# Attention slot in quarters, Newton's steps on GpSimd, and 38 loads issued by ScalarE

## The chip, the cores and the metric

One core of one Trainium2 chip. The metric is the time of one execution on the device in microseconds, as a median of runs.

## The reference, cut to what is computed

A cross attention of 16 heads of width 8 over 64 batches (128 queries, 120 keys, width 128), and then a mixture of 8 experts with the two best of each token:

```python
x = x + xattn(layernorm(x), ctx, ctx, mask, Wq, bq, Wk, bk, Wv, bv, Wo, bo)
x = x + ffn(layernorm(x), Wr, W1, b1, W2, b2)
# xattn: softmax(q k^T / sqrt(8), masked) v, 16 heads, times Wo
# ffn: probs = softmax(x Wr^T); the two largest of 8 weigh y_e = gelu(x W1_e + b1_e) W2_e + b2_e
```

## The kernel before

All instructions are written by hand, engine by engine; every engine has a `slot(n)` and runs it for n from -4 to 35. A wait on a semaphore stops the engine's own queue, and nothing behind it is issued. The scheduling is the order of the calls in those five functions.

The 64 batches make 32 chunks of two. In slot n an engine works on several chunks at once: chunk n is weighed by the softmax, chunk n+3 is normalised and projected, chunk n-1 goes through the output projection, chunks n-2 and n-3 are routed to experts. The names:

- PE (TensorE): `turn_chunk`, `project` (chunk n+3: queries and keys, L1172, L1173); `by_query` (scores by query, for the maxima alone, L1223); `by_key` (scores by key, for the softmax, L1235); `weigh` (L1250); `turn_heads`, `turn_on`, `project_out` (L1201, L1207, L1211); `turn_maxima` (L1261, once a slot); `turn_rows`, `logits`, `earlier` (router, and the ranking of tokens by expert).
- ACT (ScalarE): `exponential` (L1001, eight a slot), the copies out of PSUM, `high` (the high half of a projection, L1016), `norm_x` (L1047), `norm_rows` (L1057).
- DVE (VectorE): `best` (maxima, L682), `minus_max` (L689, L691), `low` (L671), `moments`, `gather` (mean and variance), `newton` (four steps that refine the inverse root: L735, L738, L745, L748), `route`, `position`, `choose` (routing).
- POOL (GpSimd): `root` (L553, L555: variance to the power -1/2), `add_bias`, copies, splitting of raw expert weights, and `scatter` (an indirect DMA of 128 rows, L544, four a chunk).
- SP (SyncE): nothing but DMAs. `spread` copies the projected halves from `comp` into `dense` (hi: L291, L293; lo: L295, L297); `key_blocks` (L307) and `query_blocks` (L323) copy them block by block into `kb` and `qb`; `mask_rows` (L313) writes a row of `kb`; `maxima` (L331) writes two rows of `qb` from `negm`, once the four query blocks have landed (`qblk`) and `minus_max` is done (`nm_split`). `key_blocks` waits until all four spreads have landed (`dn_in`). `by_key(n, 0)` waits for the landing of the maxima (`mrow`).

A projected value is held as the sum of two parts of lower precision (high and low), and the scores of a block are one product over 32 partitions that hold high, low, mask and maximum rows. After the slots come 40 expert tiles, whose rows are read from `xd`, and a last pass that adds the two expert results.

Of the kernel before, what the change touches and what calls it, by code (L numbers as in the profile page):

```python
# [46 lines left out]
def moe_attention(nc, x, ctx, mask, maskT, Wq, Wk, bqk, Wv, bv, Wo, bo, Wr, W1, b12, W2, out):  # L47
# [18 lines left out]
    EARLY = 3  # L66
# [9 lines left out]
    with ExitStack() as st:  # L76
# [43 lines left out]
        yy = sb("yy", [P, 4])  # L120
        shift = sb("shift", [P, 4])
        vyy = sb("vyy", [P, 4])
# [84 lines left out]
        st_done, ag_done, ve_done, root_done, nt_done, lnx_done, ln2_done, dve_chain = (  # L207
            sem(k) for k in ("st_done", "ag_done", "ve_done", "root_done", "nt_done", "lnx_done", "ln2_done", "dve_chain"))
# [3 lines left out]
        dn_in, qblk, kblk, mrow = two("dn_in"), two("qblk"), two("kblk"), two("mrow")  # L212
# [6 lines left out]
        top_max, top_sub, top_exp, top_chain, routed = (sem(k) for k in ("top_max", "top_sub", "top_exp", "top_chain", "routed"))  # L219
# [55 lines left out]
        def _(sp):  # L275
# [7 lines left out]
            def spread(c):  # L283
# [9 lines left out]
                sp.dma_start(d[2::4, :, N2:NK].bitcast(F32), comp[:, N2:NK].bitcast(F32)).then_inc(dn_in[c % 2], 16)  # L293
                sp.wait_ge(lo_done, 2 * c + 1)
# [4 lines left out]
            def key_blocks(c):  # L299

                if c < 2:
                    sp.wait_ge(kb_zero, c + 1)
                else:
                    sp.wait_ge(w_full, 8 * (c - 1))
                sp.wait_ge(dn_in[c % 2], 64 * (c // 2 + 1))
                for j in range(J):
                    sp.dma_start(kb[c % 2][R * j:R * j + R, j, :, :].bitcast(F32),  # L307
                                 dense[c % ND][R * j:R * j + R, :, N2:NK].bitcast(F32)).then_inc(kblk[c % 2], 16)

            def mask_rows(c):  # L310

                sp.wait_ge(kblk[c % 2], 64 * (c // 2 + 1))
# [35 lines left out]
            def slot(n):  # L348
                if chunk(n + 1):
                    query_blocks(n + 1)  # L350
                if n == -2:
                    sp.wait_ge(mask_dram, 16)
                if chunk(n + 2):
                    mask_rows(n + 2)
                if n == -3:
                    load_x(3)
                    load_ctx(1)
                if n == -2:
# [5 lines left out]
                if n >= -1 and n % 4 == 3 and n + 9 < NCH:  # L364
                    load_x(XGROUP[n + 9])
                if n >= -1 and n % 2 == 1 and n + 5 < NCH:
                    if n + 5 >= 2 * NC:
                        sp.wait_ge(v_full, n + 5 - 2 * NC + 2)
                    load_ctx((n + 5) // 2)
                if n + 1 in WUNITS:  # L370
                    u = WUNITS[n + 1]
                    if u >= 2:
                        sp.wait_ge(wsplit, 2 * u - 2)
                    sp.dma_start(hid[:, u % 2, :], (W1, W2)[u % 2][u // 2]).then_inc(wraw_in[u % 2], 16)
                if chunk(n + 3):
                    spread(n + 3)
# [29 lines left out]
            def step(t, n):  # L406
# [16 lines left out]
                if n == -1:  # L423
# [3 lines left out]
                    routed_to(NCH - 1 - EARLY)  # L427
# [67 lines left out]
        def _(pool):  # L495
# [52 lines left out]
            def root(n):  # L548
                i = n + 4
                pool.wait_ge(ag_done, i + 1)  # L550
                if i:
                    pool.wait_ge(nt_done, 4 * i)
                g.tensor_scalar(ve[:, :], mv[:, :, 1], 1.0, EPS, ALU.mult, ALU.add).then_inc(ve_done, 1)  # L553
                pool.wait_ge(ve_done, i + 1)
                g.tensor_tensor(ys[0][:, :], ve[:, :], minus_half[:, :], ALU.pow).then_inc(root_done, 1)  # L555
# [4 lines left out]

            def slot(n):
                if chunk(n - 4):
                    scatter(n - 4, (1,) if chunk(n - 1) else (1, 2, 3) if n < NCH + 3 else ())
                if n <= NCH + 1:
                    root(n)
                if n == -4:
                    pads(1)
# [4 lines left out]
                if chunk(n - 4) and chunk(n - 1):  # L572
                    scatter(n - 4, (2,))
                if chunk(n):
                    if n == 0:
                        pool.wait_ge(bo_done, 2)
                    add_bias(n)
                if chunk(n - 4) and chunk(n - 1):
                    scatter(n - 4, (3,))
                if n in WUNITS:  # L580
                    u = WUNITS[n]
                    e, w = divmod(u, 2)
                    pool.wait_ge(wraw_in[w], 16 * (e + 1))
                    if e >= 1:
                        pool.wait_ge(wsave[w], 16 * e)
                    g.tensor_scalar(wsp[:, 0, w, :], hid[:, w, :], 1.0, 0.0, ALU.mult, ALU.add).then_inc(wsplit, 1)
                    pool.wait_ge(wsplit, 2 * u + 1)
                    g.tensor_tensor(wsp[:, 1, w, :], hid[:, w, :], wsp[:, 0, w, :], ALU.subtract).then_inc(wsplit, 1)
                if chunk(n - 2):

                    r = n - 2
                    pool.wait_ge(ln2_done, r + 1)
                    rw = rows[r % 4]
                    g.tensor_scalar(rw[:, :, 1, 0:D], rw[:, :, 0, 0:D], 1.0, 0.0, ALU.mult, ALU.add).then_inc(rows2, 1)
# [861 lines left out]
```

## Time and profile before

| | us |
|---|---|
| median of 3 runs | 823.78 |
| lowest, highest | 822.21, 831.1 |
| the profiled execution's own time | 827.98 |
| its span | 826.2 |
| TensorE busy | 651.4 (79%) |
| VectorE busy | 602.0 (73%) |
| ScalarE busy | 533.2 (65%) |
| GpSimd busy | 451.5 (55%) |
| mean granted clock of TensorE | 0.921 |

The span goes from the first to the last instruction. DMA issues aren't counted as busy, so SyncE has no share here; its queue is read from the timeline. The matmuls' ends are modelled, so the share of TensorE is rough.

### The profile page before, as it was taken

What the parts mean: (1) busy time and instruction counts of PE and PEld (TensorE: products, weight loads), DVE (VectorE), ACT (ScalarE), POOL (GpSimd) and SP (SyncE); (2) the same over time, 40 slices, a digit from 0 to 9 for tenths busy, and PEclk for the clock granted to TensorE, in tenths of its full rate; (3) what the DMA queues carried; (4) which work ended last, traced back from release to release, by engine and by line L of the source; (5) the groups of instructions that cost most, each with busy time, mean ns of one, the idle gap of its engine ahead of it and who ended that gap; (6) DMA issues with size and microseconds to landing.
All of it is one profiled execution on the core that took longest, in us unless ns stands there. A gap on an engine that the chain in (4) does not pass through costs nothing.

```text
span 826.2 us, 18138 instructions
## 1 busy us (share of the span) xinstructions
PE 651.4 (79%) x4964; PEld 484.8 (59%) x4964; DVE 602.0 (73%) x1965; ACT 533.2 (65%) x1060; POOL 451.5 (55%) x664
## 2 busy tenths in 40 slices
PE   2567988888888888888888872799999999999500
PEld 1245656565555665556566552588888888888400
DVE  6557788888788777887888855467777777777446
ACT  3347666667666566666766652678888888888300
POOL 7122265646555554654565666247776777677710
PEclk9879999999999799998999975889999999999855
DMA  4666766776576556666666526587777777775079
GB/s 133 175 169 189 215 197 166 224 201 207 148 207 213 158 187 206 181 181 193 197 155 191 135 72 183 196 268 250 252 244 242 244 246 244 238 239 187 9 249 360
DMA packets 118904, 164.23 MB, mean 199 GB/s; under 512 B 22479, under 2 KB 77286, under 8 KB 118823
## 3 DMA queue, kind: packets, MB, share of 16 engines
q1 hardware_dynamic: 107143, 141.87, 57.4%
q0 software_dynamic: 9088, 17.07, 6.1%
q10 hardware_dynamic: 2592, 4.33, 1.4%
q8 instruction: 36, 0.59, 0.3%
q14 instruction: 45, 0.37, 0.1%
HBM read 73.07 MB, written 33.92 MB: 129 GB/s over the span
## 4 chain that ended last, share of the span: by engine, by line
PE 41%; DVE 16%; issue 13%; ACT 12%; DMA 7%; POOL 6%; SPq 4%; POOLq 0%; ACTq 0%; DVEq 0%
ACT pt L1001 6%; PE bank L1382 4%; PE bank L1399 4%; PE bank L1397 4%; PE bank L1385 4%; PE bank L1383 4%; PE bank L1398 4%; POOL y L555 3%; PE bank L1235 3%; DMA qb<-yd 3%; DMA qb<-negm 3%; PE bank L1250 2%; DVE comp L671 2%; DVE mx L682 2%; PE bank L1281 2%
## 5 line engine op out<-in xcount | busy, mean ns | idle before, releaser
L1001 ACT ACTIVATE pt<-bank,mcol 120x512 f32<-120x512 f32 x256 | 172.8, 687 | 65.3 <-PE bank L1235 64.6
L625 POOL DMA_INDIRECT yd<-vs,idt x156 | 164.8, 1056 | 87.7 <-DVE vs L953 49.2
L682 DVE TENSOR_REDUCE mx<-bank 128x4 f32<-128x480 f32 x256 | 165.6, 651 | 53.3 <-PE bank L1223 52.2
L544 POOL DMA_INDIRECT xd<-rows,posi x128 | 129.8, 1014 | 103.7 <-DVE posi L805 75.8
L939 DVE TENSOR_TENSOR qb<-hid,qb 128x512 fp32r<-128x512 f32 x156 | 109.7, 703 | 72.5 <-ACT hid L1125 71.3
L1235 PE MATMUL bank<-qb,dense 128*120 128x512 f32 x256 | 131.2, 514 | 12.6 <-DMA qb<-negm 6.4
L1122 ACT ACTIVATE qb<-bank,btile 128x512 fp32r<-128x512 f32 x156 | 107.7, 690 | 36.4 <-PE bank L1399 28.8
L1223 PE MATMUL bank<-kb,dense 128*128 128x480 f32 x256 | 105.7, 415 | 15.8 <-DMA kb<-maskd 9.2
L1125 ACT ACTIVATE hid<-bank,btile 128x512 f32<-128x512 f32 x156 | 106.5, 683 | 0.0
L1250 PE MATMUL bank<-pt,vs 120*32 120x128 f32 x2048 | 74.4, 290 | 0.0
L1250 PEld LDWEIGHTS bank<-pt,vs 120*32 120x32 f32 x2048 | 56.0, 116 | 24.9 <-issue 17.3
L1223 PEld LDWEIGHTS bank<-kb,dense 128*128 128x128 f32 x256 | 52.1, 204 | 23.3 <-issue 18.9
L1235 PEld LDWEIGHTS bank<-qb,dense 128*120 128x120 f32 x256 | 49.0, 192 | 26.9 <-ACT pt L1001 13.1
L1047 ACT ACTIVATE xn<-xres,shift,y 128x128 f32<-128x128 f32 x64 | 28.1, 486 | 53.2 <-DVE shift L748 47.2
L1211 PE MATMUL bank<-wraw,onT 128*128 128x128 f32 x128 | 32.1, 333 | 37.1 <-ACT onT L1039 36.9
L553 POOL TENSOR_SCALAR ve<-mv 128x4 f32<-128x4 f32 x38 | 7.2, 191 | 95.8 <-DVE mv L725 88.3
L1211 PEld LDWEIGHTS bank<-wraw,onT 128*128 128x128 f32 x128 | 19.5, 192 | 63.1 <-ACT onT L1039 63.1
L1016 ACT ACTIVATE comp<-bank,bias_qk 128x256 fp32r<-128x256 f32 x32 | 15.2, 474 | 50.6 <-PE bank L1173 50.6
L1201 PE MATMUL bank<-ident,ots 128*128 128x128 f32 x256 | 42.5, 291 | 1.0 <-ACT ots L1033 0.5
L555 POOL TENSOR_TENSOR y<-ve,minus_half 128x4 f32<-128x4 f32 x38 | 39.5, 1040 | 3.2
L1033 ACT ACTIVATE ots<-bank 128x512 f32<-128x512 f32 x64 | 38.1, 595 | 1.4 <-PE bank L1250 1.4
L973 DVE TENSOR_TENSOR xres<-qb,xres 128x512 f32 x32 | 22.0, 692 | 21.4 <-DMA qb<-yd 20.8
(167 smaller groups left out, 1578.8 us busy)
## 6 DMA issues: line engine op xcount, KB each, us to landing
kb<-wd SPq DMA_DIRECT2D x40, 512.0 KB, 5.1
qb<-wd SPq DMA_DIRECT2D x38, 512.0 KB, 5.1
qb<-dense SPq DMA_DIRECT2D x128, 128.0 KB
dense<-comp SPq DMA_DIRECT2D x64, 248.0 KB
kb<-dense SPq DMA_DIRECT2D x128, 120.0 KB
rows<-xd SPq DMA_DIRECT2D x39, 264.0 KB, 2.7
wd<-wsp SPq DMA_DIRECT2D x16, 512.0 KB, 4.2
qb<-yd SPq DMA_DIRECT2D x16, 512.0 KB, 5.9
```

Of the source, the lines that this page charges most:

```text
L544: g.indirect_dma_start(xd, bass.IndirectOffsetOnAxis(ap=posi[r % 4][:, bk:bk + 1], axis=0), rows[r % 4][:, bk // 2, bk % 2, :], None, boun ...
L555: g.tensor_tensor(ys[0][:, :], ve[:, :], minus_half[:, :], ALU.pow).then_inc(root_done, 1)
L625: g.indirect_dma_start(yd, bass.IndirectOffsetOnAxis(ap=idt[k][:, j:j + 1], axis=0), yrow[p.parity][:, j, :], None, bounds_check=2 * NTOK ...
L682: v.tensor_reduce(mx[c % 2][:, :, gg, b], wide[m % 2][:, 0:J * KL].rearrange("p (j k) -> p j k", j=J), op=ALU.max, axis=AX.X).then_inc(w_f ...
L939: v.tensor_tensor(hhl[:, 1, c, :], hid[:, c % 2, :], hhl[:, 0, c, :], ALU.subtract).then_inc(h_lo, 1)
L1001: a.activation(pt[i % NP][:].rearrange("p j q -> p (j q)"), scores[t % 2][0:KL, :], ACT.Exp, bias=mcol[:, 2 * c + t // G:2 * c + t // G + ...
L1122: a.activation(hhl[:, 0, c, :], bank[c][:, :], ACT.Gelu, bias=bias).then_inc(h_hi, 1)
L1125: a.activation(hid[:, c % 2, :], bank[c][:, :], ACT.Gelu, bias=bias).then_inc(h_val, 1)
L1211: t_.matmul(small[1][:, 0:D], onT[:, :], wraw[:, 3, :], start=True, stop=True).then_inc(wo_full, 1)
L1223: t_.matmul(wide[m % 2][:, 0:J * KL].rearrange("p (j k) -> p j k", j=J), dense[c % ND][:, g, b * S:(b + 1) * S], kb[c % 2][:, :, g, b * KL ...
L1235: t_.matmul(scores[t % 2][0:KL, :].rearrange("p (j q) -> p j q", j=J), dense[c % ND][:, g, N2 + b * KL:N2 + (b + 1) * KL], qb[c % 2][:, :, ...
L1250: last = t_.matmul(heads[R * j:R * j + R, g * S:(g + 1) * S], vs[c % 2][:, b, G * g + j, :], pt[(4 * w + g) % NP][:, j, :], start=True, st ...
```

## The change

The order of every engine's slot is written anew, in four quarters (a blank line ends one). Newton's steps go from VectorE to the end of `root` on GpSimd; the loads of x, context and raw weights are issued by ScalarE after `take_x`; SyncE's `spread` is cut into a high and a low half with the maxima between them, and `mask_rows` follows its own key blocks and waits for the first of them alone (`kfirst`). The maxima are transposed into another PSUM bank (`small[1]`), whose users now wait for each other. Routing starts one slot later (`EARLY` is 4).

```diff
@@ SyncE
             def mask_rows(c):
-                sp.wait_ge(kblk[c % 2], 64 * (c // 2 + 1))
+                if c == 0:
+                    sp.wait_ge(mask_dram, 16)
+                sp.wait_ge(kfirst[c % 2], 16 * (c // 2 + 1))
...
-                if chunk(n + 2):
-                    mask_rows(n + 2)
...
-                if n >= -1 and n % 4 == 3 and n + 9 < NCH:
-                    load_x(XGROUP[n + 9])
...
                 if chunk(n + 3):
-                    spread(n + 3)
+                    spread_high(n + 3)
+                if chunk(n + 1):
+                    maxima(n + 1)
+                if chunk(n + 3):
+                    spread_low(n + 3)
                 if n - 1 in WUNITS:
...
-                if chunk(n + 1):
-                    maxima(n + 1)
                 if chunk(n + 3):
                     key_blocks(n + 3)
+                    mask_rows(n + 3)
@@ GpSimd
             def root(n):
                 i = n + 4
                 pool.wait_ge(ag_done, i + 1)
...
+                g.tensor_scalar(ve[:, :], mv[:, :, 1], 1.0, EPS, ALU.mult, ALU.add).then_inc(ln_chain, 1)
+                pool.wait_ge(ln_chain, 6 * i + 1)
+                g.tensor_tensor(ys[0][:, :], ve[:, :], minus_half[:, :], ALU.pow).then_inc(ln_chain, 1)
+                pool.wait_ge(ln_chain, 6 * i + 2)
+                g.tensor_tensor(yy[0][:, :], ve[:, :], ys[0][:, :], ALU.mult).then_inc(ln_chain, 1)
+                pool.wait_ge(ln_chain, 6 * i + 3)
+                g.tensor_tensor(yy[1][:, :], yy[0][:, :], ys[0][:, :], ALU.mult).then_inc(ln_chain, 1)
+                pool.wait_ge(ln_chain, 6 * i + 4)
+                g.tensor_scalar(yy[2][:, :], yy[1][:, :], 0.5, -1.5, ALU.mult, ALU.add).then_inc(ln_chain, 1)
+                pool.wait_ge(ln_chain, 6 * i + 5)
+                g.tensor_tensor(neg[:, :], yy[2][:, :], ys[0][:, :], ALU.mult).then_inc(ln_chain, 1)
...
+                g.tensor_scalar(ys[1][:, :], neg[:, :], -1.0, 0.0, ALU.mult, ALU.add)
+                g.tensor_tensor(shift[:, :], mv[:, :, 0], neg[:, :], ALU.mult).then_inc(nt_done, 1)
@@ VectorE
-            def newton(n, k):
...
             def slot(n):
+                if chunk(n - 1):
+                    normalise(2 * n - 2)
+                if chunk(n - 2):
+                    residual(2 * n - 3)
+                route(n - 4, 0)
                 best(n + 1, 4)
+                route(n - 4, 1)
+                best(n + 1, 5)
+                route(n - 4, 2)
+                moments(n)
+                route(n - 4, 3)
+                gather(n)
+
+                position(n - 4, 0)
+                best(n + 1, 6)
+                best(n + 1, 7)
+                position(n - 4, 1)
+                route(n - 4, 4)
+                if chunk(n - 1):
+                    normalise(2 * n - 1)
+                if chunk(n + 1):
+                    minus_max(n + 1)
+                if chunk(n + 3):
+                    low(n + 3)
...
@@ ScalarE
+            def loads(n):
...
+                if n >= -1 and n % 2 == 1 and n + 5 < NCH:
+                    if n + 5 >= 2 * NC:
+                        act.wait_ge(v_full, n + 5 - 2 * NC + 2)
+                    load_ctx((n + 5) // 2)
+                if n + 1 in WUNITS:
+                    u = WUNITS[n + 1]
+                    if u >= 2:
+                        act.wait_ge(wsplit, 2 * u - 2)
+                    act.dma_start(hid[:, u % 2, :], (W1, W2)[u % 2][u // 2]).then_inc(wraw_in[u % 2], 16)
...
                 if chunk(n + 3):
                     take_x(n + 3)
+                loads(n)
+
+                exponential(n, 2)
+                exponential(n, 3)
...
@@ TensorE
             def slot(n):
                 by_key(n, 0)
+                by_key(n, 1)
+                if chunk(n - 2):
+                    project_out(2 * n - 3)
                 by_query(n + 1, 4)
+                by_query(n + 1, 5)
+                if chunk(n - 1):
+                    weigh(2 * n - 1)
...
+                if chunk(n - 3):
+                    turn_rows(n - 3)
                 if chunk(n + 3):
                     turn_chunk(n + 3)
+                if chunk(n - 4):
+                    earlier(n - 4)
+
+                by_key(n, 2)
+                by_key(n, 3)
+                by_query(n + 1, 6)
+                by_query(n + 1, 7)
...
+                by_key(n, 4)
+                by_key(n, 5)
                 if chunk(n + 1):
                     turn_maxima(n + 1)
+                by_query(n + 2, 0)
                 by_query(n + 2, 1)
                 if chunk(n):
                     weigh(2 * n)
+                if chunk(n - 1):
+                    project_out(2 * n - 2)
+                if chunk(n + 1):
+                    values(n + 1)
...
```

SyncE's queue in an odd slot in the middle of the program, before. `kb<-dense` are key blocks, `qb<-dense` query blocks, `kb<-maskd` the mask row, `dense<-comp` spreads, `qb<-negm` maxima, `wd<-wsp` the save of a split weight:

```order
L307 DMA kb<-dense 32x4x240 x4
L323 DMA qb<-dense 32x4x256 x4
L313 DMA kb<-maskd 1x16x240
L281 DMA ctxr<-in_ctx 128x480
L374 DMA hid<-in_W 128x512
L291 DMA dense<-comp 32x4x256
L293 DMA dense<-comp 32x4x240
L295 DMA dense<-comp 32x4x496
L297 DMA dense<-comp 32x4x496
L380 DMA wd<-wsp 256x1x512
L331 DMA qb<-negm 1x32x128 x2
```

The same place of SyncE's queue in the changed kernel:

```order
L312 DMA kb<-dense 32x4x240 x4
L320 DMA kb<-maskd 1x16x240
L330 DMA qb<-dense 32x4x256 x4
L292 DMA dense<-comp 32x4x256
L294 DMA dense<-comp 32x4x240
L338 DMA qb<-negm 1x32x128 x2
L300 DMA dense<-comp 32x4x496
L302 DMA dense<-comp 32x4x496
L373 DMA wd<-wsp 256x1x512
```

The mask row stands right behind its key blocks, the two loads are gone, and the maxima stand between the high and the low spreads instead of behind the save.

TensorE in the same slot before, from `turn_chunk` to the next chunk's `turn_on`; `pt,vs` is `weigh`, `xT` and `ctxr` by `wraw` the projection:

```order
L1154 MATMUL bank<-ident,xn 128x128 x2
L1235 MATMUL bank<-qb,dense 120x512
L1223 MATMUL bank<-kb,dense 128x480
L1250 MATMUL bank<-pt,vs 32x128 x16
L1172 MATMUL bank<-xT,wraw 128x256
L1173 MATMUL bank<-ctxr,wraw 128x240
L1235 MATMUL bank<-qb,dense 120x512
L1223 MATMUL bank<-kb,dense 128x480
L1207 MATMUL bank<-ident,on 128x128
```

And in the changed kernel from `turn_chunk` to `turn_maxima`; `taken,tri` to `taken,ones` is `earlier`:

```order
L1185 MATMUL bank<-ident,xn 128x128 x2
L1329 MATMUL bank<-taken,tri 128x8
L1330 MATMUL bank<-before,ones 128x8
L1329 MATMUL bank<-taken,tri 128x8
L1330 MATMUL bank<-before,ones 128x8
L1332 MATMUL bank<-taken,ones 128x8
L1271 MATMUL bank<-qb,dense 120x512 x2
L1259 MATMUL bank<-kb,dense 128x480 x2
L1239 MATMUL bank<-ident,on 128x128
L1199 MATMUL bank<-xT,wraw 128x256
L1200 MATMUL bank<-ctxr,wraw 128x240
```

The scores come two and two, the projection stands a quarter behind the transposition that it needs, and the ranking stands ahead of by_key 2 and 3; before, it stood near the end of the slot.

GpSimd's layer normalisation before, with the instruction behind it:

```order
L553 TENSOR_SCALAR ve<-mv 128x4
L555 TENSOR_TENSOR y<-ve,minus_half 128x4
L544 DMA xd<-rows,posi 70144x132
```

The same in the changed kernel:

```order
L544 TENSOR_SCALAR ve<-mv 128x4
L546 TENSOR_TENSOR y<-ve,minus_half 128x4
L548 TENSOR_TENSOR yy<-ve,y 128x4
L550 TENSOR_TENSOR yy<-yy,y 128x4
L552 TENSOR_SCALAR yy<-yy 128x4
L554 TENSOR_TENSOR neg<-yy,y 128x4
L560 TENSOR_SCALAR y<-neg 128x4
L561 TENSOR_TENSOR shift<-mv,neg 128x4
```

Six instructions follow the power where a scatter stood; VectorE's four steps are gone.

## Rows read from the trace of the kernel before

**Rows 1.** Busy by stretch: us, PE, PEld, DVE, ACT, POOL (x), clock, DMA share, GB/s.

```profile
43.60:441.60 398.00, 331.99 (x3180) 230.63 (x3180) 320.57 (x1328) 263.03 (x604) 203.54 (x314) 0.96 0.66 190
487.10:536.10 49.00, 25.59 (x149) 19.83 (x146) 25.11 (x125) 21.50 (x42) 21.98 (x33) 0.67 0.52 166
```

**Rows 2.** L1261 from 36 to 442 us: duration ns min/median/max, first and last start.

```profile
L1261 PE MATMUL bank<-ident,mx x29: 269/269/415, 38.4 to 435.6; 128*32 128x128 f32 x29
```

**Rows 3.** Waits from 100 to 440 us: us in total, times, longest.

```profile
ACT xn L1047 <- DVE shift L748: 32.3, 20, 2.0
DVE mx L682 <- PE bank L1223: 29.7, 68, 1.9
```

**Rows 4.** Timeline of SyncE's queue, 221 to 242 us: start, us, what.

```profile
221.92 1.22 SPq L331 DMA_DIRECT2D qb<-negm  x2
223.87 2.61 SPq L307 DMA_DIRECT2D kb<-dense  x4
226.52 2.54 SPq L323 DMA_DIRECT2D qb<-dense  x4
229.11 0.60 SPq L313 DMA_DIRECT2D kb<-maskd  x1
229.76 0.58 SPq L281 DMA_DIRECT2D ctxr<-in_ctx  x1
230.38 0.44 SPq L374 DMA_DIRECT2D hid<-in_W  x1
...
233.15 0.53 SPq L295 DMA_DIRECT2D dense<-comp  x1
233.72 0.60 SPq L297 DMA_DIRECT2D dense<-comp  x1
...
238.22 2.67 SPq L307 DMA_DIRECT2D kb<-dense  x4
```

**Rows 5.** Waits of SyncE's queue, 100 to 440 us: us, times, longest.

```profile
SPq L295 <- DVE comp L671: 36.1, 24, 2.3
SPq L331 <- DVE negm L691: 24.0, 23, 1.9
SPq L305 <- DMA dense<-comp: 11.2, 13, 1.3
```

**Rows 6.** The chain that ended last, around 210 us: start, us, what.

```profile
206.40 4.18 DMA qb<-negm
```

**Rows 7.** The same chain in the first 60 us.

```profile
21.54 2.44 DMA kb<-dense
```

**Rows 8.** DMA issues: times, KB each, median us to landing.

```profile
ctxr<-in_ctx SPq DMA_DIRECT2D x16, 240.0 KB, 2.9
qb<-negm SPq DMA_DIRECT2D x64, 16.0 KB, 2.3
```

**Rows 9.** VectorE's groups, 100 to 440 us: busy us, mean ns | idle before.

```profile
L748 DVE SCALAR_TENSOR_TENSOR shift<-mv,y 128x4 f32<-128x4 f32 x24 | 9.3, 388 | 0.0
...
L738 DVE SCALAR_TENSOR_TENSOR vyy<-yy,ve 128x4 f32<-128x4 f32 x24 | 7.8, 325 | 0.0
...
L735 DVE TENSOR_TENSOR yy<-y 128x4 f32<-128x4 f32 x24 | 5.3, 221 | 5.4 <-POOL y L555 5.4
...
L745 DVE SCALAR_TENSOR_TENSOR y<-vyy,y 128x4 f32<-128x4 f32 x24 | 4.2, 176 | 0.0
```

**Rows 10.** GpSimd's groups, 100 to 440 us.

```profile
L544 POOL DMA_INDIRECT xd<-rows,posi x96 | 97.5, 1016 | 80.1 <-DVE posi L805 61.3 <-issue 18.8
L555 POOL TENSOR_TENSOR y<-ve,minus_half 128x4 f32<-128x4 f32 x24 | 25.1, 1046 | 2.0
...
L553 POOL TENSOR_SCALAR ve<-mv 128x4 f32<-128x4 f32 x24 | 4.6, 190 | 38.0 <-DVE mv L725 38.0
```

**Rows 11.** Timeline of ScalarE, 0 to 3 us.

```profile
0.78 0.43 ACTq L988 DMA_DIRECT2D wraw<-in_Wq  x1
```

**Rows 12.** L771 over the whole program: duration ns min/median/max, first and last start.

```profile
L771 DVE TENSOR_TENSOR rows<-tope,tinv x32: 154/492/501, 91.5 to 511.7; 128x4 f32<-128x4 f32 x32
```

More of the change, by code:

```diff
@@ L65, in moe_attention @@
     HEAD = 3
-    EARLY = 3
+    EARLY = 4
     NQ = B // TN
@@ L119, in moe_attention @@
         ys = [sb(f"y{k}", [P, 4]) for k in range(2)]
-        yy = sb("yy", [P, 4])
+        yy = [sb(f"yy{k}", [P, 4]) for k in range(3)]
+        neg = sb("neg", [P, 4])
         shift = sb("shift", [P, 4])
-        vyy = sb("vyy", [P, 4])
         top = sb("top", [P, 2, 8])
@@ L571, in slot @@
                     set_up()
[L572 to L579, printed above, removed]
-                if n in WUNITS:
[L581 to L594, printed above, removed]
-                    g.tensor_scalar(rw[:, :, :, D:D + 1].bitcast(I32).rearrange("p b k a -> p (b k a)"), idf[:, :], 1.0, 0.0, ALU.mult, ALU.add).then_inc(rows2, 1)
-                    pool.wait_ge(rows2, 3 * r + 2)
-                    g.tensor_scalar(idf[:, :], idf[:, :], 1.0, 4.0, ALU.mult, ALU.add).then_inc(rows2, 1)
-                    pool.wait_ge(rows2, 3 * r + 3)
-                if chunk(n - 3):
-                    scatter(n - 3, (0,) if n < NCH + 2 else range(4))
+                if n in WUNITS:
+                    split_weights(WUNITS[n])
+                if chunk(n - 4):
+                    scatter(n - 4, (0, 1) if n < NCH else range(4))
             for n in SLOTS:
@@ L773, in route @@
                                     ALU.mult).then_inc(routed, 1)
-                    if r:
-                        dve.wait_ge(pos_chain, 3 * r)
-                    v.tensor_tensor(taken[:], hot[:, :, 0, :], hot[:, :, 1, :], ALU.add).then_inc(top_chain, 1)
-                else:
-                    dve.wait_ge(top_chain, 6 * r + 5)
-                    v.tensor_tensor(taken2[:, :], taken[:, 0, :], taken[:, 1, :], ALU.add).then_inc(top_chain, 1)
             def position(r, k):
@@ L1065, in slot, with take_rows @@
+            def take_rows(r):
+                act.wait_ge(x2t_full, r + 1)
+                if r:
+                    act.wait_ge(rl_full, r)
+                a.activation(x2s[:, :], small[0][:, 0:N2], ACT.Copy).then_inc(x2t_taken, 1)
             def slot(n):
                 exponential(n, 0)
+                if chunk(n - 4):
+                    top_exps(n - 4)
+                exponential(n, 1)
+                if chunk(n - 1):
+                    take_heads(2 * n - 1)
                 if chunk(n - 3):
-                    top_exps(n - 3)
+                    take_rows(n - 3)
@@ L1078, in slot @@
-                exponential(n, 3)
+                exponential(n, 4)
+                exponential(n, 5)
+                if chunk(n):
+                    take_heads(2 * n)
                 if chunk(n + 1):
```

314 lines of the change are left out of this document (140 added, 174 removed).

## The prediction

> **What bounds the kernel now.** I read the busy table by stage first, since it says where the time lies [rows 1]. From 43.6 to 441.6 us run 28 attention slots, one for each chunk of two batches; they are nearly half of the span of 826.2 us. The last four slots, a tail to 536.1 and the expert tiles follow; the edit doesn't touch the tiles' code. The transposition of the maxima (L1261) stands once in every slot, and its first and last start give the period: (435.6 - 38.4) / 28 = 14.19 us [rows 2]. Of these 14.19, by the busy shares of [rows 1], TensorE works 11.8, VectorE 11.4, ScalarE 9.4 and GpSimd 7.3. None is full, so the slot is set by waits between them.
>
> The list of waits [rows 3] is read next. ScalarE stands 32.3 us in 20 waits for the last of Newton's steps on VectorE (`shift`), and behind that wait stand the exponentials 4 to 7 of the same slot, which TensorE needs. VectorE in turn stands 29.7 us for TensorE's next scores. That is a ring through three engines in which a step is asked for right after it was started.
>
> The DMA queue of SyncE is the fourth party. One slot of it [rows 4] reads: four key blocks, four query blocks, a mask row, two loads, four spreads (two high, two low), a save, two maxima, and the next keys. The queue has slack: in 340 us, about 24 slots, it waited 36.1 us for the low halves, 24.0 for the maxima and 11.2 for the landing of the spreads [rows 5], 3.0 us a slot. But where a save of 512 KB is issued just ahead of the maxima, their landing ends a slot: 4.18 us in the chain [rows 6], after which TensorE starts.
>
> **The change, part by part.**
>
> *The quarters.* They put a quarter of a slot between a step and its user. Counted without the queue, I get the new period from VectorE, the fullest: its 11.4 us less Newton's steps. These have means of 388, 325, 221 and 176 ns, 1.11 us a slot [rows 9]; they overlap their neighbours, so that between half of it and all of it comes free, and I take half, 0.55: 10.85. It keeps waits. At the end of TensorE's first quarter stands the ranking `earlier(n-4)`, which asks for `taken2`, the last step but one of VectorE's own first quarter; by_key 2 and 3 and by_query 6 are queued behind it, and the next maximum waits for that. And `minus_max` follows two by_keys and a transposition that wait for it. The waits of L682 today are 29.7 / 24 = 1.24 us a slot [rows 3]; I take 1.2 to 1.6 for both together, and the ring gives 12.05 to 12.45, say 12.4. Today's wait of ScalarE for `shift` goes: Newton now has from the end of the first quarter to the end of the third.
>
> *Newton on GpSimd.* It adds six small instructions to the two it has. One of 128x4 takes 0.19 us beside the 1.05 of the power [rows 10]; with the wait between dependent ones I take 0.27 each, 1.6 us a slot. GpSimd goes from 7.3 to 8.9 us; the order of scatters and copies on it is new but not longer. Of a period over 12 us this costs nothing: what hides it are the 3 or more us between the moments (end of the first quarter) and ScalarE's normalisation (end of the third). If that cover is gone, it is 1.6 us a slot.
>
> *Loads on ScalarE.* 38 issues of x, context and raw weights leave SyncE's queue, at 0.44 us for a weight [rows 4], and take 0.43 each on ScalarE, as its first issue shows [rows 11]. In an odd slot there are two or three, 0.9 to 1.3 us; ScalarE holds its exponentials 2 to 7 behind them. It has 14.19 - 9.4 = 4.8 us idle, and just there TensorE stands at the ranking. I cost it at nothing; without that cover it is 1.3 us in every second slot.
>
> *The order of SyncE's queue.* This is the part that I weigh most. The maxima move ahead of the low spreads and the save, so the 4.18 us of [rows 6] fall to the 2.3 of an undisturbed maxima landing [rows 8], and TensorE's waits for them in odd slots go. But the maxima may only be written when all query blocks have landed, and the low spreads now stand behind them, and the next keys behind the landing of the low spreads. Before, the wait for the query blocks was covered by a mask row, loads and spreads, and the landing of the spreads by the save and the maxima. Now both stand bare in one ring of the queue, which I sum from the issue of the first key block to the next one:
> keys until the next issue 226.52 - 223.87 = 2.65 [rows 4]; the mask row 0.65 (its new wait for the first key block is over by then: that landing takes about what three more issues take, 2.0, and 0.4 more); three of four query issues 1.95; landing of the fourth, unknown in this trace, between the 2.44 of an undisturbed block [rows 7] and the 4.5 that a spread takes until the keys go on (233.72 to 238.22 [rows 4]), and I take 3.0, next to the 2.9 of a 240 KB load on the same queue [rows 8]; the maxima 1.22 [rows 4]; the first low spread 0.57; landing of the second, between the same 2.44 and 4.5, and I take 3.3, nearer to the low end because no maxima are queued behind it any more, though the save still is. The two high spreads go out while the query blocks land. Sum: 2.65 + 0.65 + 1.95 + 3.0 + 1.22 + 0.57 + 3.3 = 13.34; with both low ends 11.9, with both high ends 16.0. The same ring today: 2.65 + 2.6 + 0.65, in an odd slot 1.2 of loads, 1.25 + 0.57 of spreads and 3.3 of landing, 12.2 in an odd slot and 11.0 in an even one, both under 14.19, which is why the queue has its 3.0 us of waits.
>
> So the bound moves: VectorE's ring falls from 14.2 to 12.4, and the queue's ring rises from about 11.6 to 13.3. The larger is the period; with a little for two rings that are both near it I take 13.45. TensorE then waits at by_key 0 for the maxima in most slots, about 1 us.
>
> *Ends.* The last three slots have no new chunk to spread, only query blocks and maxima, so the queue's ring is open there; I give them 0.8 us each. In the tail the routing runs half a chunk later: by the program 18 scatters are left after the last slot where 16 were, two more at 1.0 us and a pause each [rows 10], but a position no longer waits behind the normalisation of the last chunk; I take 0, with 4 us either way. It ends as before with the zero rows and the load of the fourth tile's rows. At the start, loads leave the queue, and one more pair of pads precedes the first Newton on GpSimd: 0, with 2 us either way.
>
> Sum: 28 x (14.19 - 13.45) = 20.7, and 2.4, make 23.1 us. The profiled execution took 827.98 us (span 826.2), so 804.9; the median of the three runs is 0.995 of it, which gives 801.
>
> *A rule against the change.* VectorE's write of the shares (L771) takes 154 ns at the least and 492 in the median [rows 12], though it handles 128x4 elements: it is often held. The Trainium skill, "SBUF — State Buffer", section "Who interferes with whom", says that a VectorE instruction with two inputs in SBUF contends with a GpSimd instruction that reads SBUF, and that the second to start is blocked until the first has finished. This case's rows agree, and the change adds six such GpSimd instructions a slot.
>
> **The rivals.**
>
> *VectorE's ring decides (the queue doesn't).* If blocks land at 2.44 each time, the queue's ring is 11.9 and the period 12.4 to 12.8. Then 28 x 1.6 = 45 and 2.4: 828 - 47 = 781, as a median 777. For it: the landings of the quiet start [rows 7]. Against it: the SP rows of full slots.
>
> *Slower: the landings.* If the two landings add up to 7.6 instead of 6.3, say a query landing of 3.1 and spreads that take their 4.5 in every slot as in the slot of [rows 4], the ring is 14.64; TensorE waits over 2 us at each first by_key, where its granted clock (0.96 over these slots [rows 1]) has more to lose. 28 x 0.45 = 13 us more, less 2.4: 838, as a median 834. It decides from the point at which both landings exceed 7.15 us together, where the ring passes 14.19.
>
> *No change.* The ring at 14.0 to 14.2 by the same sum with landings of 7.0 to 7.15, or a new wait of the same length on TensorE at the ranking: 818 to 826 as a median.
>
> *VectorE held by GpSimd.* Eight VectorE instructions of a slot have two inputs in SBUF (`hot`, `taken`, `taken2`, `before`, two of `placed`, the shares, `topd`). If each were held for one of the new GpSimd instructions, 0.19 us, that is 1.5 us: a ring of 13.9 on VectorE, and 828 - 28 x 0.29 - 2 = 818, as a median 814. It is the skill's rule above that would bring this about; it needs every one of them to meet.
>
> **How the numbers follow.** Chances: the queue's ring at 13.0 to 13.9 (a median of 788 to 813) 0.56; VectorE's ring 0.17; no change 0.10; held by GpSimd 0.04; slower 0.13. A change of 1% is about what three runs can tell here (their own spread is 822 to 831). Faster by over 1%, under 815.5: the first two, and half of the fourth, 0.74; within 1%: 0.13; slower by over 1%: 0.13. The range leaves out most of the slower case and the low half of the second: 776 to 829.
>
> **What would show it.** Right: the transposition of the maxima every 13.2 to 13.7 us; SyncE's waits now for the query blocks' landing and for the spreads' landing, a us or more each in nearly every slot, and little for the low halves; TensorE's by_key 0 released by the maxima DMA; ScalarE's wait for `shift` gone; GpSimd 9 us a slot. Wrong: a period under 12.8 with a queue that waits for VectorE (then VectorE is the bound, and my landings were too long), or TensorE's main wait at the ranking. What would make it wrong most easily is the landing of the query blocks, which no row of this trace shows.

## The result, and the profile after

The changed kernel takes 837.25 us in the median of 10 runs (831.08 to 839.62), the kernel before, on the same chip, 823.18 (817.4 to 831.1, 10 runs). The ratio is 1.0168, with a 95% interval of 1.0132 to 1.0204: slower by 1.7%, where 801 us was forecast. The profiled execution of the changed kernel took 834.6 us with a span of 832.8, 6.6 more than the span before; that of before took 827.98, so the two profiles lie closer together than the medians. Ratios, here and below, are of each kernel's fast runs alone (three of e3's ten count as slow), so they can differ a little from those of the medians.

The busy times of the slots and of the tail, as in [rows 1], after:

```profile
42.40:444.50 402.10, 323.25 (x3167) 241.92 (x3167) 287.19 (x1197) 266.39 (x600) 230.31 (x475) 0.91 0.68 186
489.00:543.80 54.80, 25.63 (x155) 19.78 (x153) 26.70 (x132) 22.28 (x45) 30.67 (x59) 0.69 0.48 155
```

The 28 slots, from the start of by_key(0,0) to that of by_key(28,0), take 402.1 us where they took 398.0: 14.36 us a slot. VectorE lost 33 us of work and TensorE 9; GpSimd gained 27 and ScalarE 3, and are busy for 57% and 66% of the stretch. TensorE, the fullest, is at 80%: what is longer are waits. The granted clock over them fell from 0.96 to 0.91. The tail, from the last by_key to the expert tiles, takes 54.8 us where it took 49.0, and GpSimd works 31 us in it instead of 22. So the span's 6.6 us are 4.1 in the 28 slots and 5.8 in the tail; the first slot starts 1.2 earlier, the last four are 1.0 shorter and what follows the tail 1.1.

The waits of SyncE's queue after the change, 100 to 440 us (us, times, longest), against [rows 5]:

```profile
SPq L310 <- DMA dense<-comp: 44.3, 24, 4.2
SPq L336 <- DMA qb<-dense: 34.2, 21, 5.2
SPq L320 <- DMA kb<-dense: 5.0, 6, 1.9
```

The queue no longer waits for VectorE; it waits for landings, 3.3 us a slot for those of the spreads (L310) and of the query blocks (L336). Other engines' waits in the same stretch, against [rows 3]:

```profile
DVE mx L693 <- PE bank L1259: 51.3, 45, 4.4
PE bank L1259 <- DMA kb<-dense: 21.8, 8, 4.6
PE bank L1271 <- DMA qb<-negm: 14.9, 10, 3.6
PE bank L1329 <- DVE taken L760: 14.5, 19, 1.0
...
PE bank L1259 <- issue: 6.8, 3, 5.0
...
PE bank L1259 <- DMA kb<-maskd: 4.7, 1, 4.7
```

ScalarE's wait for `shift` is gone. TensorE waits for landings: 14.9 us for the maxima, and 33.3 in twelve waits of up to 5.0 us before `by_query` (L1259), where it had 1.2 in three. The first `by_query` of a chunk asks for its key blocks and its mask row. The profile names the key blocks for eight of the twelve ("issue" is a wait that it can't name), but by the trace's semaphore records all twelve end 0.09 us after the last update for the mask row, and 0.3 to 1.2 us after that for the key blocks; eleven are in odd slots. The ranking (L1329) costs 0.6 us a slot.

One odd slot and the even one behind it show the queue's ring (timeline of SyncE: start, us, what):

```profile
201.14 2.64 SPq L312 DMA_DIRECT2D kb<-dense  x4
...
204.50 2.68 SPq L330 DMA_DIRECT2D qb<-dense  x4
...
213.87 1.22 SPq L338 DMA_DIRECT2D qb<-negm  x2
...
215.78 0.60 SPq L302 DMA_DIRECT2D dense<-comp  x1
...
218.66 2.64 SPq L312 DMA_DIRECT2D kb<-dense  x4
...
221.99 2.55 SPq L330 DMA_DIRECT2D qb<-dense  x4
...
227.52 1.22 SPq L338 DMA_DIRECT2D qb<-negm  x2
...
229.41 0.60 SPq L302 DMA_DIRECT2D dense<-comp  x1
...
232.23 2.15 SPq L312 DMA_DIRECT2D kb<-dense  x3
```

From keys to keys the odd slot takes 17.52 us, the even one 13.57. Keys to query blocks 3.36 and 3.33; maxima to the end of the second low spread 2.51 and 2.49; from there to the keys 2.28 and 2.22. What differs is the way from the first query block to the maxima: 9.37 against 5.53. In the odd slot ScalarE had put three loads beside them (timeline of ScalarE):

```profile
202.36 0.35 ACTq L1063 DMA_DIRECT2D xres<-in_x  x1
...
202.75 0.49 ACTq L1066 DMA_DIRECT2D ctxr<-in_ctx  x1
...
203.29 0.63 ACTq L1081 DMA_DIRECT2D hid<-in_W  x1
```

The chain that ended last goes through the key blocks there, whose landing takes almost three times the 2.44 of [rows 7], and the loads themselves land later than in [rows 8] (second fence, DMA issues: KB each, median us to landing):

```profile
203.18 6.88 DMA kb<-dense
```

```profile
ctxr<-in_ctx ACTq DMA_DIRECT2D x15, 240.0 KB, 4.4
```

### The profile page after: what moved, and what is told of

Same layout as the page of the kernel before. It is cut to its first block, busy times and chain, and to the rows that moved or that the text cites. A ratio compares the mean times of both kernels' runs of the same rounds, so it can differ in the third digit from the quotient of the medians.

```text
span 832.8 us, 18252 instructions
## 1 busy us (share of the span) xinstructions
PE 640.4 (77%) x4964; PEld 495.5 (59%) x4964; DVE 560.4 (67%) x1813; ACT 538.1 (65%) x1060; POOL 493.1 (59%) x892
## 4 chain that ended last, share of the span: by engine, by line
PE 40%; DMA 26%; SPq 14%; issue 8%; POOL 6%; DVE 4%; ACT 1%; POOLq 0%; DVEq 0%; ACTq 0%
DMA kb<-dense 7%; DMA qb<-dense 7%; DMA dense<-comp 5%; SPq L312 5%; PE bank L1439 4%; PE bank L1437 4%; PE bank L1422 4%; PE bank L1425 4%; PE bank L1423 4%; PE bank L1438 4%; SPq L330 3%; PE bank L1271 3%; PE bank L1286 3%; PE bank L1259 3%; DMA qb<-yd 3%
## 5 line engine op out<-in xcount | busy, mean ns | idle before, releaser
L693 DVE TENSOR_REDUCE mx<-bank 128x4 f32<-128x480 f32 x256 | 160.3, 651 | 85.9 <-PE bank L1259 84.9
L995 ACT ACTIVATE pt<-bank,mcol 120x512 f32<-120x512 f32 x256 | 167.9, 687 | 38.5 <-PE bank L1271 34.9
L1259 PE MATMUL bank<-kb,dense 128*128 128x480 f32 x256 | 94.0, 452 | 56.8 <-DMA kb<-dense 27.4
L1271 PE MATMUL bank<-qb,dense 128*120 128x512 f32 x256 | 101.9, 471 | 25.6 <-DMA qb<-negm 23.9
L1259 PEld LDWEIGHTS bank<-kb,dense 128*128 128x128 f32 x256 | 49.6, 214 | 77.5 <-DMA kb<-dense 47.4
L1286 PE MATMUL bank<-pt,vs 120*32 120x128 f32 x2048 | 80.3, 305 | 0.0
L1271 PEld LDWEIGHTS bank<-qb,dense 128*120 128x120 f32 x256 | 41.9, 196 | 37.9 <-DMA qb<-negm 28.4
L675 DVE TENSOR_TENSOR xres<-bank,xres 128x128 f32<-128x128 f32 x64 | 18.3, 286 | 36.4 <-PE bank L1247 35.3
L1051 ACT ACTIVATE rows<-xres,shift,y 128x128 f32<-128x128 f32 x64 | 28.1, 494 | 14.0 <-POOL shift L561 14.0
L1437 PE MATMUL bank<-kb 128*128 128x512 f32 x80 | 32.3, 404 | 4.4 <-DVE kb L899 4.4
L1422 PE MATMUL bank<-qb,kb 128*128 128x512 f32 x80 | 34.8, 435 | 0.0
```

What stands on the lines that cost most here:

```text
L693: v.tensor_reduce(mx[c % 2][:, :, gg, b], wide[m % 2][:, 0:J * KL].rearrange("p (j k) -> p j k", j=J), op=ALU.max, axis=AX.X).then_inc(w_f ...
L995: a.activation(pt[i % NP][:].rearrange("p j q -> p (j q)"), scores[t % 2][0:KL, :], ACT.Exp, bias=mcol[:, 2 * c + t // G:2 * c + t // G + ...
L1259: t_.matmul(wide[m % 2][:, 0:J * KL].rearrange("p (j k) -> p j k", j=J), dense[c % ND][:, g, b * S:(b + 1) * S], kb[c % 2][:, :, g, b * KL ...
L1271: t_.matmul(scores[t % 2][0:KL, :].rearrange("p (j q) -> p j q", j=J), dense[c % ND][:, g, N2 + b * KL:N2 + (b + 1) * KL], qb[c % 2][:, :, ...
L1286: last = t_.matmul(heads[R * j:R * j + R, g * S:(g + 1) * S], vs[c % 2][:, b, G * g + j, :], pt[(4 * w + g) % NP][:, j, :], start=True, st ...
L1422: t_.matmul(y[:, :], w[:, 0, 1, cs], hhl[:, 0, c, :], start=c == 0, stop=False)
```

## The experiments

All ratios are to the kernel before on the same chip. "Slot" is the mean of the first 28, from the starts of by_key(n,0) in the profiled execution (before 14.21, changed 14.36). That of e1 took 827.15 us, 7.7 more than its median, up to 0.27 us a slot; e13, with the same queue on SyncE, has 13.86.

| kernel | median us | ratio, 95% interval | slot us |
|---|---|---|---|
| changed kernel | 837.25 | 1.0168 [1.0132, 1.0204] | 14.36 |
| e1_loads_sp | 819.49 | 0.9949 [0.9926, 0.9972] | 14.07 |
| e2_order | 841.11 | 1.0216 [1.0164, 1.0267] | 14.56 |
| e3_both | 828.01 | 0.9989 [0.9936, 1.0041] | 14.28 |
| e4_before_act | 852.37 | 1.0367 [1.0334, 1.04] | 15.01 |
| e5_mask_out | 813.47 | 0.9885 [0.9842, 0.9928] | 13.61 |
| e6_low_first | 800.73 | 0.9717 [0.9662, 0.9772] | 13.30 |
| e7_newton_dve | 816.65 | 0.9934 [0.9908, 0.9961] | 13.80 |
| e8_loads_late | 834.01 | 1.0145 [1.0093, 1.0196] | 14.16 |
| e9_low_first_act | 806.27 | 0.9781 [0.9723, 0.9839] | 13.42 |
| e10_low_mask | 802.33 | 0.9725 [0.9672, 0.9778] | 13.42 |
| e11_even | 800.45 | 0.9735 [0.9684, 0.9787] | 13.14 |
| e12_before_save | 821.13 | 0.9953 [0.9928, 0.9977] | 14.09 |
| e13_touch | 818.05 | 0.9926 [0.9893, 0.9959] | 13.86 |
| e14_best_newton | 802.71 | 0.9721 [0.9679, 0.9764] | 13.36 |

### Loads or order: each undone, both undone, one done alone

e1_loads_sp:

```diff
 ScalarE   -                loads(n)
 SyncE, behind query_blocks(n + 1)
 +                if n >= -1 and n % 4 == 3 and n + 9 < NCH:
 +                    load_x(XGROUP[n + 9])
 ...
```

> The changed kernel with the 38 loads back in SyncE's queue, behind the query blocks as before the change; all else as changed. Theory A (loads): the loads on ScalarE's ring run beside key and query blocks and lengthen their landings in odd slots (17 to 18.7 us against 11.3 to 13.9 in even ones). Then odd slots fall to about 14 to 15 and the time to about 810 to 820. Theory B (order): the order of SyncE's queue alone, with both landings bare in one ring, makes the slot; then the issues hide under the landing of the query blocks and the time stays at 833 to 841, or rises by up to 10. Theory C (GpSimd, quarters): 833 to 841.

The loads back on SyncE take 2.2% off the changed kernel, as theory A had it. Its odd slots, 13.2 to 18.7 us (not all above 17, as I had put it) and 16.2 in the mean, fall to 14.9; the even ones rise from 12.5 to 13.3. The same three loads now stand behind the query blocks in one queue (timeline of SyncE in e1, an odd slot):

```profile
198.90 2.54 SPq L330 DMA_DIRECT2D qb<-dense  x4
201.48 0.59 SPq L279 DMA_DIRECT2D xres<-in_x  x1
202.12 1.57 SPq L282 DMA_DIRECT2D ctxr<-in_ctx  x1
203.73 0.43 SPq L371 DMA_DIRECT2D hid<-in_W  x1
...
205.60 1.23 SPq L338 DMA_DIRECT2D qb<-negm  x2
```

From the first query block to the maxima it is 6.70 us, and the queue's waits for the landing of query blocks shrink from 34.2 to 6.7 us; those for the spreads stay (SyncE's waits, e1, 100 to 440 us):

```profile
SPq L310 <- DMA dense<-comp: 48.8, 23, 4.1
SPq L336 <- DMA qb<-dense: 6.7, 11, 1.3
```

e2_order puts SyncE's old order back and leaves the loads on ScalarE; e3_both does both:

```diff
+                if chunk(n + 2):
+                    mask_rows(n + 2)
 ...
                     spread_high(n + 3)
+                    spread_low(n + 3)
-                if chunk(n + 1):
-                    maxima(n + 1)
-                if chunk(n + 3):
-                    spread_low(n + 3)
 (the save)
+                if chunk(n + 1):
+                    maxima(n + 1)
                 if chunk(n + 3):
                     key_blocks(n + 3)
-                    mask_rows(n + 3)
```

> The changed kernel with SyncE's old order: high and low spreads together, save, maxima, key blocks, and the mask row behind the next query blocks; the loads stay on ScalarE. B (order): the landing of the query blocks is covered again, the queue's ring falls to about 12 and the time to 790 to 805. A (loads): the odd slots stay above 15 us, since loads still run beside key and query blocks: 820 to 840. C (GpSimd, quarters): 830 to 840.

> Both undone: SyncE's queue just as before the change, loads in it; the quarters and Newton's steps on GpSimd stay. A and B: 785 to 805, the slot at 12.4 to 13 and the old wait for the maxima behind the save in odd slots at most. C (GpSimd, quarters): 825 to 840, since what costs is still there.

e2 lies just above what A and C had said, e3 where C had put it: theory B, as I first put it (the old order is the cure), fell, and for e3 theory A with it. In e3 the queue's ring is relaxed (15.9 us of waits for the spreads where e1 had 48.8), and yet a slot takes 14.28; TensorE now waits 51.1 us for the maxima. So the old order is bad in the new slots too, for another reason, which e10 found below.

e4_before_act moves the loads alone, in the kernel before:

```diff
                     take_x(n + 3)
+                loads(n)
                 exponential(n, 1)
```

> The kernel before with one part of the change alone: the 38 loads issued by ScalarE behind take_x. A (loads): odd slots get longer by 1 to 2 us because the landings of key and query blocks or spreads stretch: 835 to 850. B and C: no loss, 815 to 825, as SyncE's queue gets shorter in odd slots and 1.3 us of issue on ScalarE lies in its idle time.

It is the dearest of all, 3.7%, a little more than A had said. In odd slots TensorE stands before `by_query` (L1234) for what the profile gives no releaser (first fence: its waits in 100 to 440 us; second: the chain at one of them):

```profile
PE bank L1234 <- issue: 22.3, 9, 4.1
```

```profile
217.70 3.46 issue
221.16 0.74 PE bank L1234
```

By the program that wait can only be for key blocks or the mask row, and in this kernel the mask row goes out when all key blocks have landed. It was issued at 213.97, behind the query blocks and 1.2 us after the context load. The semaphore records show that it is the mask row: its last update comes at 221.07, and all nine waits end 0.09 us after such an update. It lands 4.9 us (median) after its issue in odd slots, 2.4 in even ones and in the kernel before. The nine waits are enough to account for what the 28 slots lost, 420.3 us for 398.0; no run took the mask row out of the loads' way in this kernel.

### Is it ScalarE's time, or what the loads move?

e8_loads_late issues them at the end of ScalarE's slot, in the changed kernel:

```diff
                     take_x(n + 3)
-                loads(n)
 ...
                     norm_rows(n)
+                loads(n)
```

> The changed kernel with the loads still on ScalarE, but issued at the end of its slot (behind exponential 7), not in its first quarter. A1 (collision in place): what costs is that the loads run while key and query blocks of the ring land; at the end of the slot they meet spreads and the keys instead. If all landings are in the ring, the loss only moves: 830 to 842. If the query blocks are the sensitive ones: 815 to 825. A2 (the ring itself or ScalarE's issue time costs): 833 to 841.

e13_touch is e1 with the issues on ScalarE, and almost no data:

```diff
+                    act.dma_start(spot[0:1, 4 * k:4 * k + 4], x[0:1, 0, 4 * k % 128:4 * k % 128 + 4]).then_inc(spot_in, 16)
 ...
                     take_x(n + 3)
+                touches(n)
```

> The kernel of e1 (the loads on SyncE), and ScalarE issues 38 transfers of 16 bytes into an unused tile at the places where the changed kernel issues its loads. If ScalarE's issue time costs (0.4 us each ahead of its exponentials): 827 to 837, towards the changed kernel. If only what the loads move beside key and query blocks costs: 815 to 823, as e1.

The issues cost nothing (818.05 beside e1's 819.49). And the loss of e8 moves with the loads: SyncE's waits for query blocks fall and those for spreads rise (e8, 100 to 440 us; the changed kernel had 34.2 and 44.3):

```profile
SPq L310 <- DMA dense<-comp: 61.1, 23, 4.9
SPq L336 <- DMA qb<-dense: 15.8, 23, 1.6
```

So it is the data beside the blocks, wherever in the slot. The Trainium skill, "DMA: Bandwidth & Descriptors", section "Issuing engines are not separate DMA queues", says that transfers started by different engines run on the same 16 DMA engines and interleave, and that another engine saves issue time only; these rows agree, and here the issue time saved on SyncE was worth less than what the landings lost (e1).

### The ring of the queue: shorten it, cover a landing

e5_mask_out is e1 with the first of these edits, e6_low_first is e1 with the second alone:

```diff
                     query_blocks(n + 1)
+                if chunk(n + 2):
+                    mask_rows(n + 2)
 ...
                     key_blocks(n + 3)
-                    mask_rows(n + 3)
```

```diff
                     spread_high(n + 3)
+                    spread_low(n + 3)
                 if chunk(n + 1):
                     maxima(n + 1)
-                if chunk(n + 3):
-                    spread_low(n + 3)
 (the save)
```

> The kernel of e1 (loads back on SyncE) with the mask row behind the next query blocks again instead of between key and query blocks. B (the queue's ring: key issues, mask row, query issues, their landing, maxima, low spreads, their landing): the mask row's 0.65 us leaves the ring and lies under the landing of the query blocks; period 14.1 to about 13.45, time 798 to 806. If the slot is set elsewhere (C), e.g. by VectorE's or TensorE's order of steps from one maxima landing to the next: 815 to 822, as e1.

> The kernel of e1 with both low spreads ahead of the maxima and nothing else moved. B: the landing of the spreads is covered by the maxima's issues (1.2 us out of the ring), but the maxima run behind the low spreads' data and land 1 to 2 us later; the ring gets shorter, 800 to 812, if the queue is what holds. If the way from one maxima landing to the next sets the slot: slower than e1, 825 to 850.

Both are quicker than e1: by the ratios e5 0.6%, some 0.2 us a slot where 0.65 left the ring, and e6 2.3%, some 0.7. e6 is in B's range, e5 between B's and C's. In e5 TensorE stands longer before `by_query` (waits, e5, 100 to 440 us), 19 times until the mask row behind the query blocks has landed, where e1 has 9.2 us in eight such waits and e6 none:

```profile
PE bank L1249 <- issue: 32.9, 19, 3.1
```

In e6 the queue's waits for the spreads fall to (e6, 100 to 410 us)

```profile
SPq L310 <- DMA dense<-comp: 18.9, 18, 3.2
SPq L291 <- ACT comp L1023: 14.5, 14, 2.8
```

and it waits for ScalarE's high halves again. e9_low_first_act makes the edit of e6 in the changed kernel and leaves the loads on ScalarE; e10_low_mask is e6 with the mask row of e5.

> The changed kernel with both low spreads ahead of the maxima; the loads stay on ScalarE. If order and loads are two separate causes (A and B), the order is worth here what it was worth with the loads on SyncE (801 against 819, 2.3%), and the loads what they cost elsewhere (1.6 to 2.2%): 812 to 824. If the loads cost only because the queue's ring was tight (one cause, B): 798 to 805, as with the loads on SyncE.

> The kernel of e6 (loads on SyncE, low spreads ahead of the maxima) with the mask row also behind the next query blocks. SyncE's queue still waits 19.4 us for the spreads' landing in 340 us and 14.5 for the high halves in e6, so the ring is bare in about half of the slots: the 0.65 us are worth 3 to 9 us, 791 to 798. If the slot is now set by the way from one maxima landing to the next alone: 798 to 803.

e9 settles how the two causes hang together: with one edit the changed kernel is 2.2% faster than before, and the loads, worth 2.2% in the tight ring, cost 0.7% there (806.27 against 800.73, with intervals that overlap). TensorE's waits before `by_query` for the mask row, 33.3 us in the changed kernel, are down to 1.0 in e9. The expectation that they'd cost the same everywhere failed. In e10 the mask row brings nothing more. Between 100 and 440 us the queue now waits 32 us for ScalarE's and VectorE's halves, so its ring alone is no longer the bound; and TensorE stands before `by_query` for the mask row, as it doesn't in e6:

```profile
PE bank L1248 <- issue: 14.2, 15, 2.2
```

e10 and e3 differ in one thing, the save of a split weight, behind the maxima in e10 and ahead of them in e3: 802.33 against 828.01. e12_before_save makes that edit in the kernel before:

```diff
+                if chunk(n + 1):
+                    maxima(n + 1)
                 if n - 1 in WUNITS:
 ...
-                if chunk(n + 1):
-                    maxima(n + 1)
```

> The kernel before with one edit: the save of a split weight is issued behind the maxima, not ahead of them. The landing of 4.18 us behind a save falls to about 2.8; six of 28 slots waited for it, and with the loads in odd slots too: 3 to 12 us less, 810 to 820. If the maxima's landing was not what ended those slots: 820 to 826.

It is worth 0.5% there: 4 us, inside the 3 to 12 that I expected, but at 821.13 also inside the range for no gain. In the new slots it is worth 2.6% by the ratios (e3, e10); there `by_key` waits for the maxima in 23 of 24 slots (e3). e11_even is e10 with the loads of raw weights and the saves in even slots:

```diff
-                if n + 1 in WUNITS:
+                if n + 2 in WUNITS:
 ...
-                if n - 1 in WUNITS:
+                if n - 2 in WUNITS:
```

> The kernel of e10 with the raw weights' loads and the saves in even slots instead of odd ones, so that 768 KB move away from the context and x loads. If what is left in odd slots (13.7 to 15.5 us against 12.0 to 13 in quiet even ones) is DMA traffic in front of spreads, keys and maxima, the two kinds even out: 5 to 12 us less than e10, 783 to 793. If not the traffic but SyncE's issues count: within 4 us of e10.

The 5 to 12 us did not come: the times are within the 4 us of the other case. The profile's slot is shorter (13.14 against 13.42), but e10's profiled execution took 4 us more than its median. e6, e10 and e11 are the fastest, 2.7 to 2.8% under the kernel before, and not to be told apart.

### GpSimd

e7_newton_dve is e1, and e14_best_newton is e11, with Newton's steps back on VectorE:

```diff
                     minus_max(n + 1)
+                newton(n, 0)
                 if chunk(n + 3):
                     low(n + 3)
+                newton(n, 1)
                 route(n - 4, 5)
+                newton(n, 2)
                 best(n + 2, 0)
+                newton(n, 3)
```

> The kernel of e1 with Newton's four steps back on VectorE (behind minus_max, low, route 5 and best 0), and only the two instructions on GpSimd. C (GpSimd): the 1.7 us a slot that GpSimd loses are worth their price only where GpSimd is the bound, in the last slots and the tail, where it works without a pause: the tail shrinks by 4 to 7 us, the 28 slots stay; 812 to 816. If the port or GpSimd's length holds the slots too: below 805. If VectorE is the tighter: 820 to 830.

> The kernel of e11 (loads on SyncE, low spreads ahead of the maxima, mask row behind the query blocks, raw weights and saves in even slots) with Newton's four steps back on VectorE. If GpSimd's length makes the longer tail: the last scatter comes 4 to 6 us earlier behind the last by_key than in e11 (45.4 us) and the time is 793 to 797. If the five more scatters behind the last slot make it, because routing runs a slot later: under 2.5 us, 797 to 802. If VectorE is tight now that the queue isn't: 803 to 812.

Neither differs from its parent beyond the intervals. From the start of by_key(31,0) to the last scatter it is 45.0 us in e7 and 46.8 in e1, 45.6 in e14 and 45.4 in e11, not the 4 us or more less that I expected, so Newton's steps are at most a small part of the longer tail. The scatters in it, from by_key(31,0) to the expert rows, were before, after and in e14 (GpSimd's groups; busy, mean ns | idle before):

```profile
L544 POOL DMA_INDIRECT xd<-rows,posi x20 | 20.2, 1008 | 12.7 <-issue 6.3 <-DVE posi L805 5.7 <-POOL idf L597 0.8
```

```profile
L536 POOL DMA_INDIRECT xd<-rows,posi x24 | 23.8, 991 | 10.0 <-issue 8.4 <-POOL idf L574 1.6
```

```profile
L550 POOL DMA_INDIRECT xd<-rows,posi x24 | 24.3, 1014 | 16.1 <-DVE posi L822 7.5 <-issue 7.0 <-POOL idf L575 1.6
```

Four more scatters, at about 1.28 us with their pause, take 5.1 us of GpSimd's time, near the tail's 5.8. But its waits for positions, 5.7 us before, are gone after the change, so that scatters and idle time together only go from 32.9 to 33.8. With the steps gone (e14) GpSimd waits 7.5 us for positions instead. What makes the tail longer stays open: that it is routing a slot later is likely, but that part was not undone by itself.

## Why the prediction was wrong

*What bounds the kernel, and where the bound moves: right.* The forecast was that the queue's ring would take over from the ring through VectorE, with waits for both landings in nearly every slot, little for the low halves, and ScalarE's wait for `shift` gone. All of that is in the rows above, and e5, e6 and e9 show that it is this ring: what leaves it, or is covered in it, comes off the slot, in e5 a third of it. One sign failed: by_key 0 waited for the maxima in 10 of 24 slots, not in most, and TensorE's larger wait, 33.3 us before `by_query`, is one for which I had no term. The 834 of the rival "Slower: the landings" is 3 us off, in part by luck: it gave the spreads' landing 4.5 and the query blocks' 3.1, and by the sums below they are 3.1 and 4.0; nor did it think of the loads.

*The order of SyncE's queue: the sum was too short.* It gave 13.34; measured over 24 slots of the changed kernel (84 to 433 us, worked out from the timeline as above) it is 14.55. Keys to query blocks 3.30 forecast, 3.73 measured; query blocks to maxima 4.95 and 5.96; maxima to the end of the low spreads 2.39 and 2.59; the rest of the spreads' landing 2.70 and 2.26. The term that failed is the landing of the query blocks, named as the weakest: in even slots the way to the maxima is 5.04, as forecast, in odd ones 6.88.

*Loads on ScalarE, costed at nothing: the step that failed.* I priced the issue on ScalarE, rightly (e13), and not what the transfers do to the landings on SyncE's queue: of the query blocks, in the very term that had just been laid bare, and of the key blocks and the mask row, for which `by_query` waits. It is worth 18 us here (e1), more than the 14 us by which the change lost; without it the forecast would still have been too low, by the 18 us between e1 and 801. Of those, the ring without the loads is 14.2 in e1 by the same sum: its maxima stand behind the loads' issues in odd slots (0.8 us after the landing), and all terms but the last are a few tenths longer than I took them (in e13 the sum is 14.0).

*The 4.18 us behind a save.* Right, and more than thought: e3 against e10. But for that gain the maxima need only pass the save. That they also passed the low spreads laid the spreads' landing bare (e6, e9).

*The quarters.* With the queue as it was before, they and the move of Newton's steps bring nothing (e3, 0.9989), though VectorE lost 1.19 us of work a slot in the changed kernel, where I had counted half of 1.11. With the queue eased, 28 slots take 25.6 us less than before (e6: 372.4 us for 398.0); the period is 13.1 to 13.5 in e6, e9, e10, e11 and e14, not the 12.4 that I gave VectorE's ring. What holds these last is open: in e10 TensorE waits 30.6 us for the maxima's landing between 100 and 410 us. The quarters were not undone by themselves.

*Newton on GpSimd.* No cost that these runs can tell, as forecast (e7, e14); GpSimd works 8.2 us a slot, not 8.9. The rule of the Trainium skill, "SBUF — State Buffer", section "Who interferes with whom", showed no cost: the write of the shares, 492 ns in the median before [rows 12], has these durations (min/median/max) with six more GpSimd instructions a slot:

```profile
L770 DVE TENSOR_TENSOR rows<-tope,tinv x32: 143/155/543, 109.7 to 518.4; 128x4 f32<-128x4 f32 x32
```

The two long ones of the 32, 543 and 432 ns, are where a GpSimd instruction had just started (93 and 47 ns earlier); they end 11 and 21 ns after it. That agrees with the rule, but in the new order this write seldom meets a GpSimd instruction. That each long write of before was held by GpSimd is not shown: most of those met a scatter, and others that met one took 159 to 189 ns.

*Ends.* The tail was set at 0 with 4 us either way and is 5.8; I counted two scatters more and set earlier positions against them. Four more are in it; the earlier positions came (GpSimd's 5.7 us of waits for them are gone), and the tail is longer all the same.

*Chances.* Those for "faster" add up to 0.75, not 0.74, and those for "within 1%" to 0.12; it changes nothing in the argument.

## What to carry to other kernels

A transfer that is moved to another engine's queue costs by what lands beside it, not by its issue: look which landings are waited for bare at that time. When a DMA is moved forward in a queue, see what its old place covered; here the maxima had to pass a save of 512 KB, and passing two spreads more turned a gain of 2% into a loss of 2%. Where a ring sets the slot, small costs have their full price: the same loads cost 2.2% where the queue's ring did, and 0.7%, not clear of the noise, where it did not. Slack on that queue alone is no cover: in e4 it was TensorE that waited for a landing.

## What the runs showed of the hardware

Loads on a second hardware queue stretch what is under way on the first: query blocks that reached the maxima's issue in 5.0 us in even slots took 6.9 in odd ones, up to 9.4, and the loads landed later themselves, a 240 KB context load in 4.4 us (median) instead of 2.9. In one queue behind the blocks, the same loads left them nearly alone: the last of them landed 5.1 us after the first issue in odd slots, 4.8 in even ones (e1), against 6.8 and 4.9 in the changed kernel. I hadn't expected that a kernel with slack on that queue (the one before) would lose most by it, 3.7% in e4: a 15 KB mask row, behind the query blocks in SyncE's queue, took 4.9 us to land beside the loads and 2.4 without.
